# Splitting the table load over two queues and reordering the start of a fused gated cross-attention and 4-bit FFN kernel

## What was changed

The table load is cut in two. A part of 68 columns (the scales of the short chunk, the one-hot rows and indices of gate and up, gates and shifts) is issued by ScalarE as its first instruction; the other 153 columns stay third in SyncE's list, behind x. The 40 columns with group counts are gone, as constants stand in the instructions. VectorE works on the small part ahead of x's statistics, copies the second half of turned x out of PSUM between statistics and aggregation (ScalarE did), and makes the rest of `scale_left` and the down indices after the one-hots. GpSimd places the short parts earlier and the down parts once probs are made. TensorE turns table 0 before the score, into another PSUM bank.

```diff
-C_SCALES = 0
-C_ROW_GU = COLS
-C_ROW_D = C_ROW_GU + ROWS
-C_GROUPS = C_ROW_D + ROWS
-C_TOP = C_GROUPS + N_IDX
-C_GATES = C_TOP + N_IDX
-C_LEFT_GU = C_GATES + 2
-C_IDX = C_LEFT_GU + 2
-C_SHIFT, C_SHIFT_FOUR, C_SHIFT_ALL, C_NIBBLES, C_NIBBLE = range(C_IDX + N_IDX, C_IDX + N_IDX + 5)
-T_COLS = C_NIBBLE + 1
+N_GU_IDX = 2 * KT
+DOWN_SCALES = BLOCKS * GD
+C_ROW_D = 0
+C_LEFT_GU = C_ROW_D + ROWS
+C_SHIFT_FOUR, C_SHIFT_ALL, C_NIBBLE = range(C_LEFT_GU + 2, C_LEFT_GU + 5)
+C_DOWN_IDX = C_NIBBLE + 1
+C_SCALES = C_DOWN_IDX + PICKS
+C_FIRST = C_SCALES + DOWN_SCALES + LONG_COLS
+C_ROW_GU = C_FIRST + GU_COLS - LONG_COLS
+C_GATES = C_ROW_GU + ROWS
+C_SHIFT, C_NIBBLES = C_GATES + 2, C_GATES + 3
+C_GU_IDX = C_NIBBLES + 1
+T_COLS = C_GU_IDX + N_GU_IDX
...
-        halves = [psum[:, bank].bitcast(BF16).rearrange("p (s n) -> p s n", s=2) for bank in range(6)]
-        table_ps = [halves[4][:, 0], halves[3][:, 0], halves[1][:, 0], halves[1][:, 1], halves[3][:, 0], halves[3][:, 1], halves[1][:, 1]]
+        halves = [psum[:, bank].bitcast(BF16).rearrange("p (s n) -> p s n", s=2) for bank in range(7)]
+        table_ps = [halves[6][:, 0], halves[3][:, 0], halves[1][:, 0], halves[1][:, 1], halves[3][:, 0], halves[3][:, 1], halves[1][:, 1]]
...
-            sp.dma_start(table_words[:, :], tables_in).then_inc(tables_loaded, 16)
+            sp.dma_start(table_words[:, 0:C_FIRST], tables_in).then_inc(tables_loaded, 16)
...
+            pool.wait_ge(first_loaded, 16)
+            pool.wait_ge(turn_cleared, 1)
+            pool.tensor_copy(gu_rows(0, short_units), four_times(high_half(scales[:, short_cols]), GI)).then_inc(short_placed, 1)
+            pool.wait_ge(scale_step, 1)
+            pool.tensor_copy(gu_rows(1, short_units), four_times(high_half(scale_left[:, short_cols]), GI)).then_inc(short_placed, 1)
             pool.memset(zeros_to_turn[:, :, :, :].rearrange("p s b r -> p (s b r)").bitcast(I32), 0).then_inc(turn_cleared, 1)
...
-            pool.wait_ge(tables_loaded, 16)
-            pool.wait_ge(turn_cleared, 1)
-            pool.tensor_copy(gu_rows(0, short_units), four_times(high_half(scales[:, short_cols]), GI)).then_inc(short_placed, 1)
-            pool.wait_ge(scale_step, 1)
-            pool.tensor_copy(gu_rows(1, short_units), four_times(high_half(scale_left[:, short_cols]), GI)).then_inc(short_placed, 1)
             pool.wait_ge(ctx_mean_made, 1)
             pool.tensor_scalar(ctx_neg[:, :], ctx[:, :], -1.0, ctx_mean, ALU.mult, ALU.add).then_inc(ctx_centred, 1)
-            for n, source in enumerate((scales, scale_left)):
-                pool.tensor_copy(gu_rows(n, long_units), four_times(high_half(source[:, long_cols]), GI)).then_inc(scales_placed, 1)
+            pool.wait_ge(tables_loaded, 16)
+            pool.tensor_copy(gu_rows(0, long_units), four_times(high_half(scales[:, long_cols]), GI)).then_inc(scales_placed, 1)
+            pool.wait_ge(rest_step, 1)
+            pool.tensor_copy(gu_rows(1, long_units), four_times(high_half(scale_left[:, long_cols]), GI)).then_inc(scales_placed, 1)
             pool.wait_ge(hot_made, 1)
             pool.tensor_copy(w_gu[0][0][:, :, SHORT:SHORT + SUMS].rearrange("p t (m g) -> p m t g", m=2), hot_gu[:, :, :, 0:GI]).then_inc(sum_hot_made, 1)
+
+            pool.wait_ge(probs_made, 1)
             for n, source in enumerate((scales, scale_left)):
-                pool.tensor_copy(down_rows(n), four_times(high_half(source[:, GU_COLS:COLS]), GD)).then_inc(down_scales_placed, 1)
-            left = scale_left[:, GU_COLS:COLS]
+                pool.tensor_copy(down_rows(n), four_times(high_half(source[:, down_cols]), GD)).then_inc(down_scales_placed, 1)
+            left = scale_left[:, down_cols]
             pool.tensor_tensor(down_rows(2), four_times(left, GD), four_times(high_half(left), GD), ALU.subtract).then_inc(down_scales_placed, 1)
...
-            def group_step(n):
-
+            def group_step(n, at, cols, groups, step):
+
+                source = table_words[:, at:at + cols.stop - cols.start]
                 if n == 0:
-                    dve.scalar_tensor_tensor(out=index[:, 0, :], in0=idx, scalar=0.0, in1=tables[:, C_GROUPS:C_GROUPS + N_IDX],
-                                             op0=ALU.is_lt, op1=ALU.mult).then_inc(index_step, 1)
+                    dve.tensor_scalar(index[:, 0, cols], source, 0.0, float(groups), ALU.is_lt, ALU.mult).then_inc(step, 1)
                 elif n == 1:
-                    dve.wait_ge(index_step, 1)
-                    dve.tensor_tensor(index[:, 1, :], index[:, 0, :], idx, ALU.add).then_inc(index_step, 1)
+                    dve.wait_ge(step, 1)
+                    dve.tensor_tensor(index[:, 1, cols], index[:, 0, cols], source, ALU.add).then_inc(step, 1)
                 else:
-                    dve.wait_ge(index_step, 2)
-                    dve.scalar_tensor_tensor(out=index[:, 2, :], in0=index[:, 1, :], scalar=0.0, in1=tables[:, C_TOP:C_TOP + N_IDX],
-                                             op0=ALU.max, op1=ALU.min).then_inc(index_step, 1)
+                    dve.wait_ge(step, 2)
+                    dve.tensor_scalar(index[:, 2, cols], index[:, 1, cols], 0.0, float(groups - 1), ALU.max, ALU.min).then_inc(step, 1)
...
+            dve.wait_ge(first_loaded, 16)
+            dve.tensor_tensor(scale_left[:, short_cols], scales[:, short_cols], high_half(scales[:, short_cols]), ALU.subtract).then_inc(scale_step, 1)
+            group_step(0, C_GU_IDX, gu_picks, GI, index_step)
+            group_step(1, C_GU_IDX, gu_picks, GI, index_step)
+            dve.wait_ge(scale_step, 1)
+            dve.wait_ge(turn_cleared, 1)
+            last_parts(short_units, short_cols, short_placed)
+            group_step(2, C_GU_IDX, gu_picks, GI, index_step)
             dve.wait_ge(x_loaded, 16)
             bn_stats(0, x[:, :])
+            dve.wait_ge(x_turned, 2)
+            dve.tensor_scalar(xT[:, 2:4, :], xT_ps[1].rearrange("p (t m) -> p t m", t=2), -1.0, None, ALU.mult).then_inc(second_xT_copied, 1)
             bn_aggr(0)
             dve.wait_ge(moments_made, 1)
             dve.wait_ge(ident_d_made, 1)
             dve.tensor_scalar(mean_diag[:, :], ident_d[:, :], moments[:, 0, 0:1], None, ALU.mult).then_inc(mean_diag_made, 1)
+            one_hots()
             dve.wait_ge(tables_loaded, 16)
-            dve.tensor_tensor(scale_left[:, :], scales, high_half(scales), ALU.subtract).then_inc(scale_step, 1)
-            group_step(0)
-            group_step(1)
-            dve.wait_ge(scale_step, 1)
-            dve.wait_ge(turn_cleared, 1)
-            last_parts(short_units, short_cols, short_placed)
-            group_step(2)
-            one_hots()
+            dve.tensor_tensor(scale_left[:, 0:short_cols.start], scales[:, 0:short_cols.start], high_half(scales[:, 0:short_cols.start]),
+                              ALU.subtract).then_inc(rest_step, 1)
+            for n in range(3):
+                group_step(n, C_DOWN_IDX, down_picks, GD, down_index_step)
...
+            dve.wait_ge(rest_step, 1)
             last_parts(long_units, long_cols, scales_placed)
...
+            act.dma_start(table_words[:, C_FIRST:T_COLS], first_in).then_inc(first_loaded, 16)
             act.wait_ge(half_pow_made, 1)
...
-            for half in range(2):
-                act.wait_ge(x_turned, half + 1)
-                act.activation(xT[:, 2 * half:2 * half + 2, :], xT_ps[half].rearrange("p (t m) -> p t m", t=2),
-                               ACT.Copy, scale=-1.0).then_inc(xT_copied, 1)
+            act.wait_ge(x_turned, 1)
+            act.activation(xT[:, 0:2, :], xT_ps[0].rearrange("p (t m) -> p t m", t=2), ACT.Copy, scale=-1.0).then_inc(xT_copied, 1)
             act.wait_ge(spread, 1)
             act.activation(ctx_means[:, :], spread_ps, ACT.Copy).then_inc(means_copied, 1)
             act.wait_ge(moments_made, 1)
             act.activation(x_neg[:, :], x[:, :], ACT.Identity, bias=moments[:, 0, 0:1], scale=-1.0).then_inc(x_centred, 1)
-            act.wait_ge(tables_loaded, 16)
+            act.wait_ge(first_loaded, 16)
             act.activation(tanhs[:, :], tables[:, C_GATES:C_GATES + 2], ACT.Tanh).then_inc(tanhs_made, 1)
...
             pe.matmul(spread_ps, ctx_mean.broadcast_to([P, P]), ident[:, :], start=True, stop=True).then_inc(spread, 1)
 
+            pe.wait_ge(ident_b_made, 1)
+            pe.wait_ge(short_placed, 3)
+            turn_tables((0,))
             for t in range(KT):
                 if t % 2 == 0:
                     pe.wait_ge(ctxT_copied, t // 2 + 1)
-                    pe.wait_ge(xT_copied, t // 2 + 1)
+                    pe.wait_ge((xT_copied, second_xT_copied)[t // 2], 1)
                 pe.matmul(score_ps, xT[:, t, :], ctxT[:, t, :], start=(t == 0), stop=False)
             pe.wait_ge(mean_diag_made, 1)
             pe.wait_ge(means_copied, 1)
             pe.matmul(score_ps, mean_diag[:, :], ctx_means[:, :], start=False, stop=True).then_inc(scored, 1)
 
-            pe.wait_ge(ident_b_made, 1)
```

(40 more changed lines are left out.)

## The program it belongs to

```python
def _dequant(qweight, scales, qzeros, g_idx):      # W[k,n] = scales[g_idx[k],n] * (w4[k,n] - (z4[g_idx[k],n]+1))
    shifts = jnp.arange(PACK, dtype=jnp.uint32) * BITS
    w = (qweight.astype(jnp.uint32)[:, None, :] >> shifts[None, :, None] & MAXQ).reshape(-1, qweight.shape[1])
    z = ((qzeros.astype(jnp.uint32)[:, :, None] >> shifts[None, None, :] & MAXQ) + 1).reshape(qzeros.shape[0], -1)
    s = scales[g_idx]
    return (w.astype(scales.dtype) - z[g_idx].astype(scales.dtype)) * s

def attention(ctx, q):                             # key and value are both ctx; softmax over the keys
    sim = jnp.einsum('ncs,nds->ncd', ctx, q) * 128 ** (-0.5)
    return jnp.einsum('ncd,nds->ncs', jax.nn.softmax(sim, axis=1), ctx)

x = x + jnp.tanh(g_xattn[0]) * attention(ctx, layernorm(x))
n = layernorm(x)                                   # 512 wide, FFN 1376 wide
x = x + jnp.tanh(g_ffn[0]) * ((silu(n @ Wg) * (n @ Wu)) @ Wd)
```

## Baseline

| | before |
|---|---|
| median of 2 runs | 53.01 us (52.89 to 53.14) |
| profiled execution: time | 53.06 us |
| profiled execution: span from first to last instruction, slowest core | 51.5 us |
| PE (TensorE matmul) busy | 47.1 us, 91% |
| DVE (VectorE) busy | 34.8 us, 67% |
| ACT (ScalarE) busy | 22.7 us, 44% |
| POOL (GpSimd) busy | 20.2 us, 39% |
| table_words load | 130.5 KB, 4.0 us from issue to landing |
| ctx, x loads | 256 KB each, 3.1 and 3.3 us |

### Profiler output for the unedited kernel

One profiled execution on the slowest core, in us unless ns is written; L12 is line 12 of the kernel. 1 busy time (PEld: TensorE's weight loads), 2 busy tenths in 40 slices (PEclk: granted clock), 3 DMA queues, 4 the chain that ended last, 5 costly groups with the idle time before them and its releaser, 6 DMA issues.

```text
span 51.5 us, 1004 instructions; the slowest of 8 cores (50.8 to 51.5 us)
## 1 busy us (share of the span) xinstructions
PE 47.1 (91%) x242; PEld 29.3 (57%) x242; DVE 34.8 (67%) x76; ACT 22.7 (44%) x46; POOL 20.2 (39%) x50
## 2 busy tenths in 40 slices
PE   1999999799999999999999999999999999999800
PEld 1666999394675556152352454352378788888500
DVE  0001785699994799699899999995498997400330
ACT  0916995434529399284392537098350004002000
POOL 3798299900168924868000973008071000000000
PEclk9999999999999999999999999999999999999999
DMA  0186399699995100000000000000000000000023
GB/s 0 17 279 209 109 172 148 181 324 286 286 331 196 24 0 0 0 6 0 0 0 0 0 0 0 0 0 0 13 0 0 0 0 0 0 0 0 0 95 108
DMA packets 1753, 3.59 MB, mean 70 GB/s; under 512 B 202, under 2 KB 1098, under 8 KB 1620
## 3 DMA queue, kind: packets, MB, share of 16 engines
q1 hardware_dynamic: 1604, 3.46, 24.5%
q10 hardware_dynamic: 144, 0.07, 0.5%
HBM read 3.27 MB, written 0.26 MB: 69 GB/s over the span
## 4 chain that ended last, share of the span: by engine, by line
PE 87%; DVE 3%; issue 2%; ACT 1%; DVEq 1%; ACTq 0%
PE psum L724 39%; PE psum L745 18%; PE psum L675 6%; PE psum L694 3%; PE psum L683 3%; PE psum L767 2%; PE psum L739 2%; PE psum L790 2%; PE psum L752 2%; PE psum L690 2%; PE psum L757 2%; DVE probs L498 1%; PE psum L732 1%; PE psum L810 1%; PE psum L761 1%
## 5 line engine op out<-in xcount | busy, mean ns | idle before, releaser
L724 PE MATMUL psum<-w,x2T 128*128 128x512 f32 (+2 forms) x48 | 21.5, 568 | 0.0
L724 PEld LDWEIGHTS psum<-w,x2T 128*128 128x128 f32 x48 | 8.0, 189 | 6.4 <-issue 5.7
L419 DVE SCALAR_TENSOR_TENSOR w<-words,psum 128x512 f32<-128x512 uint8 (+1 forms) x19 | 10.9, 619 | 0.8 <-PE psum L694 0.6
L745 PE MATMUL psum<-w_down,hiddenT 128*128 128x266 f32 (+1 forms) x40 | 9.5, 386 | 0.0
L745 PEld LDWEIGHTS psum<-w_down,hiddenT 128*128 128x128 f32 x40 | 7.3, 190 | 1.8 <-issue 0.7
L427 DVE SCALAR_TENSOR_TENSOR w_down<-down_words,psum 128x512 f32<-128x512 uint8 (+1 forms) x9 | 5.6, 683 | 1.4 <-PE psum L690 1.3
L580 ACT ACTIVATE pool_scales<-psum 128x512 f32<-128x512 f32 (+1 forms) x7 | 4.0, 572 | 5.2 <-PE psum L694 4.2
L276 POOL TENSOR_TENSOR w<-pool_words,pool_scales 128x512 f32<-128x512 bf16 (+1 forms) x5 | 5.5, 1101 | 2.0 <-ACT pool_scales L580 1.7
L363 DVE BATCH_NORM_STATS2 stats<-x 128x6 f32<-128x512 f32 x2 | 1.4, 694 | 5.9 <-DMA x<-x_in 4.9
L279 POOL TENSOR_TENSOR w_down<-pool_words,pool_scales 128x512 f32<-128x512 bf16 x2 | 2.3, 1162 | 5.2 <-ACT pool_scales L580 5.2
L675 PE MATMUL psum<-const-bfloat16-1.0 128*128 128x256 bf16 x14 | 3.1, 414 | 1.1 <-PEq L101 1.1
(11 more groups left out here) (120 smaller groups left out, 65.2 us busy)
## 6 DMA issues: line engine op xcount, KB each, us to landing
words<-words_in SPq DMA_DIRECT2D x2, 512.0 KB, 7.0
down_words<-down_in SPq DMA_DIRECT2D x1, 1024.0 KB, 11.0
words<-words_in SPq DMA_DIRECT2D x2, 176.0 KB, 3.1
ctx<-ctx_in SPq DMA_DIRECT2D x1, 256.0 KB, 3.1
x<-x_in SPq DMA_DIRECT2D x1, 256.0 KB, 3.3
table_words<-tables_in SPq DMA_DIRECT2D x1, 130.5 KB, 4.0
out<-y SPq DMA_DIRECT2D x1, 128.0 KB, 1.8
zq<-zeros_in SPq DMA_DIRECT2D x1, 88.0 KB, 3.6
```

The source lines that it names most:

```text
L419: dve.scalar_tensor_tensor(out=w_gu[c][gu][:, t, 0:WIDTH[c]], in0=byte(words[c][:, gu, :], t), scalar=-CENTRE, in1=gather_bank(n)[:, 0:WID ...
L724: mm = pe.matmul(psum[:, acc_bank[c][gu], 0:width], x2T[:, t, :], w_gu[c][gu][:, t, 0:width], start=(t == 0), stop=(t == KT - 1), skip_gro ...
L745: return pe.matmul(down_ps[half][:, 0:width], hiddenT[:, i, :] if stationary is None else stationary, w_down[:, i, at:at + width], start=( ...
```

## Forecast, written ahead of the run

Bound up to 10.4 us by the attention's chain (loads, turns, score, exp, probs), then by TensorE. Sum -0.36 + 0.2 + 0.05 = -0.1 us, taken as -0.2 for tighter packing: 52.8 us, range 52.3 to 53.3.

## Measured

The kernel now needs 0.83% more time.

| | before | changed |
|---|---|---|
| median | 53.21 us (23 runs) | 53.87 us (24 runs) |
| ratio to before | | 1.0083, 95% interval 1.0058 to 1.0109 |
| profiled execution: time, span | 53.06 us, 51.5 us | 53.78 us, 52.2 us |
| DVE busy, instructions | 34.8 us, 76 | 35.6 us, 81 |

The kernel became 0.8% slower, some 0.44 us (53.21 x 0.0083). The medians lie 0.66 us apart, as 11 of the 24 runs of the changed kernel took 54.1 to 54.75 us, with one or two cores at 52.5 us or more, and the ratio leaves such runs out of both kernels.

The account below looks back on a forecast made before the run.

Parts of the forecast that it names:

- where the end is set: From 10.43 us on TensorE hardly pauses, so the kernel's end moves by what probs moves.
- x's statistics: Start of VectorE's work on x: the sum holds no delay for it, only 0.2 us for the later score reduction.
- the small load: The split-off table load at the kernel's start: may delay ctx by 0.05 us.
- the wait of the aggregation: VectorE copies x's second half only once turned, at 6.23 us, to 6.6, and then aggregates the moments to 6.8.
- the down index steps: Three dependent VectorE steps of some 0.24 us, ending at 8.5; the score reduction then starts 0.2 us later than 8.31.
- the strongest way to a slower kernel: Down index steps meet GpSimd's ctx_neg and wait: 0.4 us more in front of the score reduction, giving 53.3 us.
- probs: VectorE instruction of 0.66 us while GpSimd places down parts; with placing held, 0.28 to 0.30, a gain of 0.36.
- exp: ScalarE's table 0 copy, just ahead of exp, is made early: gains at most 0.07 us, eaten by the later reduction.

## Looking back

### Why the prediction was wrong

It forecast 52.8 us, a gain of 0.2; the kernel lost 0.44 us (ratio 1.0083).

**Main cause.** The reduction of the scores starts later (0.84 us, median of the cores), and of what was taken out again in a run the three dependent index steps for the down weights cost most. They are tiny (128x12) but stood between a score complete at 8.57 us, its scale ready at 8.62, and a reduction started at 9.36. With these steps alone moved to a later wait, the changed kernel ran at 0.9994 of the time before (0.9965 to 1.0023) instead of 1.0083 (1.0058 to 1.0109), and the reduction came 1.01 us behind the one-hots instead of 1.58. Put alone into the kernel before, the steps made it 1.0153 (1.0117 to 1.0188). Why the rest of the change then comes out even is argued from the traces: later statistics and a second load stand on one side, a shorter probs and an exp that comes sooner on the other.

**Right: where the end is set.** The forecast said that the end moves by what probs moves. From the end of probs to the first half of y it is 38.21 or 38.22 us on every core of the changed kernel, and 38.20 or 38.21 before on seven of eight.

**Wrong, and the failing step: x's statistics were left where they were, and the small load was given 0.05 us.** The forecast says that the small load "may delay ctx by 0.05" and moves nothing else at the start. It laid VectorE's list out from statistics at 4.90 us and had the reduction of the scores start at 8.5, a loss of 0.2 us. On that core, core 1, the statistics started at 6.11 and the reduction at 9.36. From the one to the other it took 3.25 us, less than the 3.6 that were laid, so the late statistics mis-sized this loss, and what stands behind them did not. On that core the later reduction (+1.05 us, 8.31 to 9.36), the stretch from it to probs (-0.02) and the shorter probs (-0.30) add up to the 0.73 us by which the end of probs moved (10.28 to 11.01), where the forecast had +0.2, +0.05 and -0.36. In the median of the cores the statistics started at 5.66 us, 0.68 later.

- One half of the 0.68: ctx came 0.37 and x 0.34 us later in the profile. With the load cut in two and nothing else changed, the time rose by 0.46% (0.11 to 0.80%), about 0.25 us.
- The other half was not seen at all. VectorE uses the small load 0.18 to 0.21 us behind ScalarE's first use of ctx, on all cores, so the work put ahead of the statistics is not early but stands in their way. On one core x was there at 4.66 us and its statistics started at 5.02. That VectorE could do the first table part for nothing before x came was the silent assumption. No run took this part away, so its share in the time is open.

The Trainium skill, DMA: Bandwidth & Descriptors, "Issuing engines are not separate DMA queues", says that loads started by different engines run on the same 16 DMA engines and interleave; the trace agrees, with the first uses of both loads within 0.21 us of each other.

**Over-sized: the wait of the aggregation.** Its end was laid 1.9 us behind the start of the statistics (4.90 to 6.8). It was 1.29 us on core 1 (6.11 to 7.40), against 0.98 before: turned x was there as soon as the late statistics had ended. So 0.61 us of the sum came back here, while the steps from there to the reduction took 1.96 us (7.40 to 9.36) where 1.7 were laid (6.8 to 8.5). With the copy of the second half of turned x given back to ScalarE, aggregation started 0.80 us behind the statistics again instead of 1.12, and the time was 1.0026 (0.9992 to 1.006).

**Right in kind, short in size: the down index steps.** They were laid at 0.7 us to the reduction and took 1.07 (8.29 to 9.36). The forecast even took another 0.1 us off its sum, as the steps might pack tighter; they packed looser. The stretch was named as the strongest way to a slower kernel, at 0.4 us: with GpSimd's ctx_neg running from 8.73 us, the third step stood at 0.61 us instead of 0.17 and the reduction followed its start by 0.52 instead of 0.20 us. The Trainium skill, SBUF — State Buffer, "SBUF: two separate sides", describes the port pair that VectorE and GpSimd share as an exclusive lock: of a GpSimd instruction and a VectorE one of certain kinds, the one that starts first holds it for the whole instruction, and the other waits. The traces agree with it: the step ends at 9.45 us (8.84 + 0.61), 0.03 behind ctx_neg (8.73 + 0.69), and in the kernel with the copy given back the step took 0.17 us on the five cores where it started 0.06 or 0.07 us ahead of ctx_neg. No run took ctx_neg away.

**Right in kind, over-sized: probs.** The forecast took a gain of 0.36 us from core 1, the one core that the page shows, and expected 0.28 to 0.30 us for probs. Probs did fall there, from 0.65 to 0.35 us, but on five of eight cores it had been at 0.34 to 0.35 all along. Holding the down parts back alone gave 0.9972 (0.9939 to 1.0006), about 0.15 us.

**Under-sized: exp.** At most 0.07 us was given to the early table copy, and held to be lost again. From the reduction to probs it is now 1.30 to 1.31 us on all cores; before, four cores had 1.54 or 1.55. That is 0.2 us on those cores, and nothing on core 1 (1.32 before), the slowest. That the early table copy is what brings it is not shown: with the down index steps alone put into the kernel before, where the table copy stays in its old place, the stretch is 1.31 to 1.32 us on all cores too, as the reduction then comes late enough.

### What to carry to other kernels

Work in the list of the engine that sits on the chain is not free because its operands are small: three dependent steps of 128x12 took 0.75 us undisturbed, and should go where that engine already waits for something else. The small load here did not land early for being issued on another queue beside a large one; before work is put ahead of a critical instruction, ask when its own input lands. A contention read on the slowest core must be looked up on the other cores before its price goes into the sum.

### What the runs showed that was not expected

The small load of 34.0 KB took 3.0 us from issue to landing on core 2, beside 2.9 us for ctx with 256 KB issued at the same time:

```profile
ctx<-ctx_in SPq DMA_DIRECT2D x1, 256.0 KB, 2.9
...
table_words<-first_in ACTq DMA_DIRECT2D x1, 34.0 KB, 3.0
```

TensorE took nearly twice as long for the score on single cores, each time one where ctx had come late. Core 5 of the changed kernel with the down index steps moved to the wait for x2 (its first profile), and core 7 of the same profile for comparison (start us, us):

```profile
4.73 1.09 PE L765 MATMUL psum<-ident,ctx 128*128 128x128 f32 x4 [0.49 <-DMA ctx<-ctx_in]
...
7.39 2.02 PE L783 MATMUL psum<-ctxT,xT 128*128 128x128 f32 x8
```

```profile
4.28 1.09 PE L765 MATMUL psum<-ident,ctx 128*128 128x128 f32 x4
...
6.65 1.11 PE L783 MATMUL psum<-ctxT,xT 128*128 128x128 f32 x8
```

The same eight passes took 2.02 against 1.11 us, though the granted clock of core 5 is recorded as 1.00, the upper level of 2.4 GHz, throughout; TensorE had idled 0.49 us between its warm-up and ctx. In the profile of the kernel before with only its load cut in two, core 1 idled 1.02 us there and took 1.97 us for the score. On core 0 of the changed kernel an idle time of 0.53 us had no such effect, so the idle time alone does not decide it.

The cores with the slow score are those that ended last. In the three profiled executions of 54.27, 54.37 and 54.44 us (the load cut in two alone, the down index steps moved, the second copy of turned x given back to ScalarE) four cores have spans of 52.6 to 52.8 us; their score took 1.82 to 2.03 us. The other cores have at most 51.8 us. Executions of 54.0 us or more are common with two loads, 24 of 60 (one of them, at 60.27 us, with a granted clock down to 0.84), and rare with one: 3 of 75 for the kernel before and the one with the down parts held back. With the load cut in two and nothing else changed they were 3 of 10. Whether this is a further price of the second load is not shown. What sets the slower score off was not pursued, and no ratio above rests on it.
